# Four probability rows for tiles 0 to 3 of a causal attention layer, and output weights loaded in twelve parts

**Profile.** One profiled execution on the slowest core, in us unless ns is written; L12 is line 12 of the kernel. 1 busy time (PEld: TensorE's weight loads), 2 busy tenths in 40 slices (PEclk: granted clock), 3 DMA queues, 4 the chain that ended last, 5 costly groups with the idle time before them and its releaser, 6 DMA issues.

```text
span 759.1 us, 14805 instructions
## 1 busy us (share of the span) xinstructions
PE 658.7 (87%) x5082; PEld 473.3 (62%) x5082; DVE 562.9 (74%) x1210; ACT 448.4 (59%) x1213; POOL 308.1 (41%) x395
## 2 busy tenths in 40 slices
PE   5998997998773858689899899999999999999884
PEld 4555666697332547457567567767767776787663
DVE  4677775857355787879779779988888997987633
ACT  3774452333235666775785775866867677678311
POOL 2006775500575445537437437345523732310000
PEclk9998999799997979999999999999999999999997
DMA  9210801834129333333544554665657565665600
GB/s 321 78 53 31 306 1 53 274 116 146 35 65 224 84 92 67 71 67 81 98 88 95 100 93 98 127 114 97 135 106 121 124 132 121 146 142 131 113 7 8
DMA packets 220347, 82.67 MB, mean 109 GB/s; under 512 B 197265, under 2 KB 214517, under 8 KB 220272
## 3 DMA queue, kind: packets, MB, share of 16 engines
q1 hardware_dynamic: 218352, 78.61, 44.5%
q0 software_dynamic: 768, 2.06, 0.8%
q10 hardware_dynamic: 1152, 1.05, 0.4%
HBM read 29.30 MB, written 4.19 MB: 44 GB/s over the span
## 4 chain that ended last, share of the span: by engine, by line
PE 41%; DVE 18%; issue 11%; ACT 10%; DMA 9%; POOL 6%; SPq 3%; ACTq 0%; DVEq 0%; POOLq 0%
PE psum L647 39%; DMA arena<-arena 6%; ACT arena L1170 2%; DVE arena L1611 2%; DVE arena L1620 2%; DVE arena L1669 2%; SPq L615 2%; DVE arena L1346 1%; ACT arena L1181 1%; POOL arena L1906 1%; DVE arena L1628 1%; DMA x<-in_x 1%; ACT arena L1231 1%; SPq L594 1%; ACT consts L1202 1%
## 5 line engine op out<-in xcount | busy, mean ns | idle before, releaser
L647 PE MATMUL psum<-arena 128*128 128x128 f16 (+6 forms) x4598 | 610.7, 292 | 74.4 <-ACT arena L1170 14.4
L647 PEld LDWEIGHTS psum<-arena 128*128 128x128 f16 (+2 forms) x4598 | 418.2, 122 | 236.6 <-issue 76.9
L1181 ACT ACTIVATE arena<-arena 128x128 f16<-128x128 f32 (+7 forms) x128 | 99.5, 778 | 117.2 <-DVE arena L1616 91.3
L1620 DVE SCALAR_TENSOR_TENSOR arena<-arena 128x128 f16<-128x128 f32 (+7 forms) x128 | 114.1, 892 | 40.2 <-ACT arena L1181 38.9
L1611 DVE TENSOR_REDUCE arena<-psum 128x1 f32<-128x128 f32 (+7 forms) x128 | 95.0, 742 | 18.5 <-PE psum L647 18.4
L1170 ACT ACTIVATE arena<-psum,arena 128x128 f32<-128x128 f32 (+7 forms) x128 | 94.3, 736 | 11.7 <-DVE arena L1611 11.6
L1778 POOL TENSOR_SCALAR ln_t<-ln_mv 128x1 f32<-128x1 f32 (+1 forms) x28 | 7.6, 272 | 97.9 <-DVE ln_mv L1302 96.7
L1911 POOL TENSOR_TENSOR dtb<-arena,route 128x512 f16<-128x512 f32 x21 | 24.7, 1177 | 50.0 <-ACT route L1239 50.0
L1231 ACT ACTIVATE arena<-psum 128x128 f32<-128x128 f32 x160 | 41.6, 275 | 5.3 <-PE psum L647 5.3
L1906 POOL TENSOR_TENSOR arena<-arena 128x512 f32<-128x512 f32 x24 | 38.3, 1598 | 10.2 <-DVE arena L1669 9.6
L1780 POOL TENSOR_TENSOR arena<-arena,half_neg 128x4 f32<-128x4 f32 x40 | 41.1, 1027 | 3.3
(11 more groups left out here) (194 smaller groups left out, 813.9 us busy)
## 6 DMA issues: line engine op xcount, KB each, us to landing
arena<-in_W SPq DMA_DIRECT2D x16, 352.0 KB, 7.7
arena<-in_wqkv SPq DMA_DIRECT2D x20, 256.0 KB, 2.8
arena<-arena SPq DMA_TRANSPOSE x134, 3.2
arena<-in_W SPq DMA_DIRECT2D x8, 256.0 KB, 4.0
arena<-in_wo SPq DMA_DIRECT2D x1, 2048.0 KB, 10.9
arena<-in_wmod SPq DMA_DIRECT2D x3, 512.0 KB, 5.1
arena<-in_W_in SPq DMA_DIRECT2D x1, 1156.0 KB, 9.6
x<-in_x SPq DMA_DIRECT2D x2, 512.0 KB, 5.5
```

Of the source, the lines that this page charges most:

```text
L647: return nc.tensor.matmul(out, lhsT=lhsT, rhs=rhs, start=start, stop=stop)
L1181: ac(ph[:, n % 2, 0:keys(n)], pr[:, n % 2, 0:keys(n)], ACT.Copy, scale=rinv[:, n % 4:n % 4 + 1]).then_inc(p_hi, 1)
L1620: stt(ph[:, n % 2, keys(n):2 * keys(n)], pr[:, n % 2, 0:keys(n)], rinv[:, n % 4:n % 4 + 1], ph[:, n % 2, 0:keys(n)], ALU.mult, ALU.subtrac ...
```

**Timings so far.**

- median of 3 runs: 763.05 us (761.25 to 767.74)
- profiled execution: its own time, and its span: 760.94 us, 759.1 us
- busy: TensorE (PE), VectorE (DVE), ScalarE (ACT), GpSimd (POOL): 658.7, 562.9, 448.4, 308.1 us
- granted TensorE clock, mean over the span: 0.955
- first and last exponential of attention (L1170) start at: 228.5 us, 708.0 us

**Task.**

```python
# layer 1, x: (1, 1024, 256)
q = rope(layernorm(q)); k = rope(layernorm(k))       # 16 heads, 4 kv heads, 128 wide
scores = einsum("bhqd,bhkd->bhqk", q, k) / sqrt(128)
attn = softmax(where(causal, scores, -inf))
out = einsum("bhqk,bhkd->bhqd", attn, v)             # times sigmoid(gate)
x = x + ga * ((out * sigmoid(gate)) @ w_o.T)
h = silu(h @ w_gate) * (h @ w_up)                    # h: layernorm of x, modulated
x = x + gb * (sparsify_2to4(h) @ w_down)
```

**Change tried.** For heads below 64 (tiles 0 to 3) the rows `pr` and `ph` become four half-length rows in the same memory. For these heads scores and row maximum run 5 steps ahead in place of 4, and exponential and inverse 4 in place of 3; `split_hi` stays at 3 steps ahead, but comes ahead of ScalarE's other work of the step. From head 64 on everything stands as before. The output weights are loaded in twelve parts of 256 KB, one in every second step from -1 to 21, behind the transposes and the other SyncE work of the step.

```diff
--- before.py
+++ after.py
@@ -128,6 +128,7 @@
     7: {"PE": [("shout", 7)]}, 8: {"A": [("shout", 7), ("combine", 7)]},
 }
 SPLIT_AT = range(0, 16, 2)
+OUTPUT_PARTS_AT = range(-1, 23, 2)
 BESIDE = {
@@ -159,7 +160,9 @@
 }
 NHEADS = NT * HQ
-S_AHEAD, EXP_AHEAD, LO_AHEAD, PV_AHEAD = 4, 3, 2, 0
+SHORT = 4 * HQ
+S_AHEAD, EXP_AHEAD = (5, 4), (4, 3)
+HI_AHEAD, LO_AHEAD, PV_AHEAD = 3, 2, 0
 TILE_AT = {"stats": 2, "norm": 2, "rstd": 2}
@@ -168,7 +171,7 @@
     steps = [(None, FIRST)]
-    for n in range(-S_AHEAD, NHEADS + 2 * HQ):
+    for n in range(-S_AHEAD[0], NHEADS + 2 * HQ):
         t, h = divmod(n, HQ)
         works = {}
         for eng, placed in (BESIDE[h] if n >= 0 else {}).items():
@@ -202,6 +205,14 @@
     return n is not None and 0 <= n < NHEADS
+def due(n, ahead):
+    if n is not None and 0 <= n + ahead[0] < SHORT:
+        return n + ahead[0]
+    if n is not None and SHORT <= n + ahead[1] < NHEADS:
+        return n + ahead[1]
@@ -221,8 +232,9 @@
     jobs = []
     turns = 0
     for n, works in steps:
-        if n is not None and live(n + S_AHEAD):
-            jobs.append((("S", *head(n + S_AHEAD)), f"S{(n + S_AHEAD) % 2}"))
+        scored = due(n, S_AHEAD)
+        if scored is not None:
+            jobs.append((("S", *head(scored)), f"S{scored % 2}"))
         for at, work in enumerate(works.get("PE", ())):
             slots = ALL_SLOTS if n is None and at < 12 else MAIN_SLOTS
             if work[0] == "wo" and work[2]:
@@ -368,9 +380,12 @@
         v = v_words.bitcast(F16).rearrange("p (i v n) -> p i v n", i=NT, v=2)
         ffn_staged = [v_words[:, 2 * 512:3 * 512], v_words[:, 3 * 512:4 * 512]]
         qT = r.take(HQ * P).bitcast(F16).rearrange("p (v h t) -> p v h t", v=2, h=HQ)
-        pr = two(T)
+        pr_words = r.take(2 * T)
+        pr = pr_words.rearrange("p (b n) -> p b n", b=2)
+        pr_of = lambda n: pr_words.rearrange("p (b n) -> p b n", b=4)[:, n % 4] if n < SHORT else pr[:, n % 2]
         ph_words = r.take(2 * T)
         ph = ph_words.bitcast(F16).rearrange("p (b n) -> p b n", b=2)
+        ph_of = lambda n: ph_words.bitcast(F16).rearrange("p (b n) -> p b n", b=4)[:, n % 4] if n < SHORT else ph[:, n % 2]
         PT_words = r.take(3 * T)
         PT = PT_words.bitcast(F16).rearrange("p (b j t) -> p b j t", b=3, j=2 * NT)
         neg_w = r.take(P).rearrange("p (qk d) -> p qk d", qk=2)
@@ -589,10 +604,14 @@
             def load_output_weights():
                 for n in range(2):
                     load_ffn(n)
-                sp.dma_start(wo, wo_d.rearrange("(h p) n -> p h n", p=P)).then_inc(loaded["wo"], 16)
-                for j in range(4):
-                    sp.dma_start(wdown[:, 2 * j:2 * j + 2, :],
-                                 wdown_d.rearrange("(b p j) n -> j p b n", b=2, j=4)[j]).then_inc(loaded["wffn"], 16)
+            def load_output_part(j):
+                if j < 8:
+                    sp.dma_start(wo[:, 2 * j:2 * j + 2, :], wo_d.rearrange("(h p) n -> p h n", p=P)[:, 2 * j:2 * j + 2, :]
+                                 ).then_inc(loaded["wo"], 16)
+                else:
+                    sp.dma_start(wdown[:, 2 * j - 16:2 * j - 14, :],
+                                 wdown_d.rearrange("(b p j) n -> j p b n", b=2, j=4)[j - 8]).then_inc(loaded["wffn"], 16)
             def turn_p(n):
                 i, b = n // HQ, n % 3
@@ -601,7 +620,7 @@
                 elif n == 1:
                     turned(sp, 2)
                 sp.wait_ge(p_lo, n + 1)
-                sp.dma_start_transpose(PT[:, b, 0:2 * (i + 1), :], ph[:, n % 2, 0:2 * keys(n)]).then_inc(p_turned[b], 16)
+                sp.dma_start_transpose(PT[:, b, 0:2 * (i + 1), :], ph_of(n)[:, 0:2 * keys(n)]).then_inc(p_turned[b], 16)
             def turn_qk(work):
                 _, i, c = work
@@ -628,6 +647,8 @@
                         sp.dma_start(out_d[0, i * P:(i + 1) * P, :], x[:, i, :]).then_inc(stored, 16)
                 if n is None:
                     load_output_weights()
+                elif n in OUTPUT_PARTS_AT:
+                    load_output_part(OUTPUT_PARTS_AT.index(n))
             sp.wait_ge(stored, 16 * NT)
@@ -952,7 +973,7 @@
                     g = rest[0]
                     job = work[:2]
                     if i == 0 and g == 0:
-                        pe.wait_ge(loaded["wo"], 16)
+                        pe.wait_ge(loaded["wo"], 16 * 8)
                     ps = bank(job) if g else claim(job)
                     taken(pe, ("O", i, g))
                     for h in range(4 * g, 4 * g + 4):
@@ -987,8 +1008,9 @@
                     last.then_inc(is_filled(work), 1)
             for n, works in steps:
-                if n is not None and live(n + S_AHEAD):
-                    scores(n + S_AHEAD)
+                scored = due(n, S_AHEAD)
+                if scored is not None:
+                    scores(scored)
                 for work in works.get("PE", ()):
                     beside_pe(work)
                 if n is not None and live(n + PV_AHEAD):
@@ -1165,9 +1187,11 @@
                 i, h = head(n)
                 eng.wait_ge(maxed, n + 1)
                 landed(eng, ("S", i, h))
-                if n >= 2:
+                if n >= SHORT:
                     eng.wait_ge(p_lo, n - 1)
-                ac(pr[:, n % 2, 0:keys(n)], bank(("S", i, h))[:, 0:keys(n)], ACT.Exp, bias=nmax[:, n % 4:n % 4 + 1],
+                elif n >= 4:
+                    eng.wait_ge(p_lo, n - 3)
+                ac(pr_of(n)[:, 0:keys(n)], bank(("S", i, h))[:, 0:keys(n)], ACT.Exp, bias=nmax[:, n % 4:n % 4 + 1],
                    accum_out=rsum[:, n % 4:n % 4 + 1]).then_inc(is_drained(("S", i, h)), 1)
             def scale_sum(n):
@@ -1176,9 +1200,14 @@
             def split_hi(n):
                 eng.wait_ge(rinv_ready, n + 1)
-                if n >= 2:
+                if SHORT <= n < SHORT + 2:
+                    p_landed(eng, 2 * n - SHORT - 4)
+                    p_landed(eng, 2 * n - SHORT - 3)
+                elif n >= SHORT:
                     p_landed(eng, n - 2)
-                ac(ph[:, n % 2, 0:keys(n)], pr[:, n % 2, 0:keys(n)], ACT.Copy,
+                elif n >= 4:
+                    p_landed(eng, n - 4)
+                ac(ph_of(n)[:, 0:keys(n)], pr_of(n)[:, 0:keys(n)], ACT.Copy,
                    scale=rinv[:, n % 4:n % 4 + 1]).then_inc(p_hi, 1)
             def beside_act(work):
@@ -1264,13 +1293,17 @@
                     ac(hsT[:, 4 * g:4 * g + 4, :], ps.rearrange("p (h t) -> p h t", h=4), ACT.Copy).then_inc(is_drained(work), 1)
             for n, works in steps:
-                if n is not None and live(n + EXP_AHEAD):
-                    exponential(n + EXP_AHEAD)
-                    scale_sum(n + EXP_AHEAD)
+                powered = due(n, EXP_AHEAD)
+                if powered is not None:
+                    exponential(powered)
+                    scale_sum(powered)
+                halved = n + HI_AHEAD if n is not None else None
+                if live(halved) and halved < SHORT:
+                    split_hi(halved)
                 for work in works.get("ACT", ()):
                     beside_act(work)
-                if n is not None and live(n + EXP_AHEAD):
-                    split_hi(n + EXP_AHEAD)
+                if live(halved) and halved >= SHORT:
+                    split_hi(halved)
         @block.vector
@@ -1617,8 +1650,8 @@
             def split_lo(n):
                 eng.wait_ge(p_hi, n + 1)
-                stt(ph[:, n % 2, keys(n):2 * keys(n)], pr[:, n % 2, 0:keys(n)], rinv[:, n % 4:n % 4 + 1],
-                    ph[:, n % 2, 0:keys(n)], ALU.mult, ALU.subtract).then_inc(p_lo, 1)
+                stt(ph_of(n)[:, keys(n):2 * keys(n)], pr_of(n)[:, 0:keys(n)], rinv[:, n % 4:n % 4 + 1],
+                    ph_of(n)[:, 0:keys(n)], ALU.mult, ALU.subtract).then_inc(p_lo, 1)
             def gated(i, g):
                 job = ("O", i, g)
@@ -1746,10 +1779,11 @@
                     gated((n - 1) // HQ, (n - 1) % HQ // 4)
                 for work in works.get("A", ()):
                     beside_dve(work)
-                if n is not None and live(n + EXP_AHEAD):
-                    invert_sum(n + EXP_AHEAD)
-                if n is not None and live(n + S_AHEAD):
-                    row_max(n + S_AHEAD)
+                powered, scored = due(n, EXP_AHEAD), due(n, S_AHEAD)
+                if powered is not None:
+                    invert_sum(powered)
+                if scored is not None:
+                    row_max(scored)
                 for work in works.get("B", ()):
                     beside_dve(work)
```

**After the run.** The edit saved 0.55% of the run time.

The changed kernel takes 760.69 us (median of 20 runs, 755.0 to 766.01); the kernel before takes 764.32 us (median of 20, 761.25 to 771.17). The ratio is 0.9945, with a 95% interval from 0.9921 to 0.9968: 0.55%, or 4.2 us, faster. 749 us were forecast.

What follows compares the result with a forecast made beforehand. The prediction saw SyncE and DMA queues bounding the start, engines waiting for each other in tiles 0 to 3, and TensorE near full in tiles 4 to 7. It summed 763 - 7 - 8 + 1 = 749 us, range 739 to 759 us.

Steps and rivals of the forecast that it cites:

- The weights loaded ahead of the first steps: Start of attention: SyncE's issue of output weights costs 4 us late issue plus 4 us slow landing; 7 of 8 us counted.
- ScalarE's 25.9 us for the inverse: Tiles 0 to 3, 260 to 400 us: ScalarE's wait ahead of the high half for the same step's inverse mostly goes.
- VectorE's 12.7 us for the high half: Tiles 0 to 3, 260 to 400 us: VectorE's wait for ScalarE's high half mostly goes, as it is written earlier.
- TensorE gets 7 to 8 us back: Tiles 0 to 3: of about 12 us waiting for the exponential that frees a score bank, 7 to 8 us return.
- The score banks stay two: Tiles 0 to 3: with two score banks and VectorE about 80% busy, the rest becomes other waits.
- Tiles 4 to 7 keep their order and gain nothing: Tiles 4 to 7: order unchanged and TensorE near full, so no gain.
- the change of distance at head 64: At head 64: one step is left without scores, which may cost 1 us.
- The strongest way to the slower side: Twelve 256 KB parts ahead of transposes each cost TensorE about 1 us, new bank waits swallow the rest: about 768 us.

**Why the prediction was wrong: the gain came from a buffer it left out, and the run-ahead cost time.**

The direction was right; the size was not: 14 us were forecast, 4.2 us measured (ratio 0.9945, 0.9921 to 0.9968), and 760.69 us lie outside the range of 739 to 759 us. The main cause of the measured outcome is the difference of two effects of opposite sign. Four probability rows gain time, and the run-ahead (scores, exponential and inverse a step earlier, the high half ahead of ScalarE's other work) costs time. With four probability rows alone, at the old distances, in the old order and with the old loads, the kernel took 757.16 us, 0.9899 of before (0.9846 to 0.9952). With the four rows and the twelve parts but without the run-ahead it took 752.79 us, 0.9877 (0.9832 to 0.9922), while the whole change, beside it on the same chip, took 760.60 us, 0.9975 (0.9943 to 1.0006). So the rows bring about 1%, and the run-ahead takes 7.8 us back.

- *The weights loaded ahead of the first steps cost 8 us, of which 7 come back.* Mis-sized. With the twelve parts alone the kernel took 764.75 us, 0.9971 of before (0.9933 to 1.0008), about 2 us by the ratio. With no load of these weights at all the kernel before came to only 0.994 (0.9897 to 0.9983). The stall was real, and read rightly: the first transpose landed after 7.40 us, and after 2.35 us with the parts. Tile 0 took 55.2 us from the first low half to the seventeenth, in a second profile 53.0 us. But with the loads gone tile 0 took 50.0 us, and by head 64 the trace had lost those 5 us again (217.8 us against 218.1 us). A stall at the start isn't a term that can be added to the end: the steps behind it are held by other waits. One of them is in the traces: ScalarE waited 17.2 us for transposes to release a row in the kernel before, still 17.7 us with the parts alone, and 13.8 us with no such loads at all.
- *The stall has two ways out, and the change takes both.* The time from the first low half to the third fell from 11.7 us to 6.1 us with the parts alone, and to the same 6.1 us with the rows alone, the loads still in place and the first transpose still landing after 7.55 us. In the kernel before, the high half of head 2 had to wait until head 0's transpose released one of the two rows:

```profile
243.21 0.35 DVE L1620 SCALAR_TENSOR_TENSOR arena<-arena 128x128 f16<-128x128 f32 x1 [5.45 <-ACT arena L1181]
```

  This row of VectorE's timeline before is the low half of head 2, after 5.45 us of idling for that high half. Two cures of one wait don't add up; the forecast counted the loads' part in full and the rows' part not at all.
- *The rows were taken for a mere condition of the run-ahead.* This is the step that failed by omission. From 230 to 450 us ScalarE waited 17.2 us in eight pieces for a DMA transpose to release a row (18.5 us in the second profile of before); with four rows that wait is gone from the list, and heads 0 to 64 went from 218.1 to 209.6 us. Four rows `pr` came together with four rows `ph`, but the wait that vanished is the one for `ph`, which the transpose reads. It was not among the waits that the forecast read, which were those of the inverse and of the high half.
- *ScalarE's 25.9 us for the inverse and VectorE's 12.7 us for the high half mostly go, and TensorE gets 7 to 8 us back.* Their first half came true and the conclusion did not. In the changed order ScalarE waits for the inverse only once more, for 1.4 us, and VectorE's wait for the high half (13.2 us from 230 to 450 us without the run-ahead) is gone from its list. But ScalarE now stands at the head of its step for the row maximum: 54.4 us from 230 to 450 us, where without the run-ahead it stood 45.0 us for the inverse. The old order had this wait behind the step's other work, the new one has it ahead. That work comes later, and VectorE's waits for it grew from 7.1 to 14.3 us; in all, VectorE's waits for ScalarE fell a little, but they now stand ahead of work that frees projection banks and makes q and k. TensorE's wait for such a bank rose from 6.7 to 8.9 us. TensorE asks for scores a step sooner, while the transposes of q and k keep their place: its wait for them rose from 1.8 to 5.9 us, and its wait for the exponential only fell from 13.4 to 10.7 us (within heads 0 to 64 from 12.5 to 10.7 us). Where 7 to 8 us were to come back, 2 to 3 did. The forecast also spread this wait over 170 us of these tiles, and they take 218 us; a larger stretch would have made its gain larger still.
- *Where the cost of the run-ahead lies.* From head 0 to head 64 TensorE waited 37.0 us in place of 33.8 us and was busy 175.98 us in place of 173.25 us, which makes 5.9 of the 6.0 us between 213.1 and 207.1 us. The lead-in adds 0.9 us: from the last table load to the first low half it took 5.5 us without the run-ahead and 6.4 us with it. Together that is the 6.9 us between the two spans (750.7 and 757.6 us).
- *The clock, which the forecast left out.* The 2.7 us of more busy time are hardly more work: about as many matmuls ran (1494 and 1483), but the granted clock stood at its lower level of 1.2 GHz for 27.3 us of heads 0 to 64 with the run-ahead and for 20.5 us without it. Over the whole kernel its median was 0.952 in twelve runs of the change and 0.958 in the six without the run-ahead beside it. The rows' gain passes through it in the same way: the lower level held for 30.7 us in both profiles of the kernel before and for 23.9 us with the rows alone, where TensorE was busy 172.7 us in place of 175.7 us. Two profiles of the change itself differ as much, though (34.1 and 27.3 us), and no run holds the clock fixed. So how much of each effect is the clock's, and whether the longer waits bring it down, is not shown.
- The Trainium skill, page "PSUM — Partial Sum Buffer", section "Engine vs sequencer instructions", says that the queues of ScalarE, VectorE and GpSimd are strict FIFO. The trace agrees: in the 54.4 us in which ScalarE stood for the row maximum, the work behind the exponential in its order didn't overtake it, and VectorE waited 14.3 us for that work.
- *The score banks stay two, so the rest of TensorE's wait becomes other waits.* Other waits took its place, but not because of the two banks. With four score banks TensorE's wait for the exponential vanished, and its waits for VectorE and for DMA transposes grew; heads 0 to 64 took 212.8 us, as with two banks (213.1 and 215.2 us in two profiles of the change). The tempo of these tiles doesn't hang on the banks.
- *Tiles 4 to 7 keep their order and gain nothing, and the change of distance at head 64 may cost 1 us.* Right within what can be seen: heads 64 to 127 took 262.0 us before and 263.0 us in its second profile, 264.9 and 263.1 us in two profiles of the change. No 1 us for the change of distance shows either: heads 64 to 127 took 263.1 us with the run-ahead and 263.4 us without it.
- *The strongest way to the slower side was twelve parts delaying transposes.* It didn't happen: with the parts added to the four rows the time went from 0.9899 to 0.9877 of before, within the intervals. The time was lost by another road, the run-ahead.

What stays open: whether the greater distance or the earlier place of the high half costs more, as they were only taken out together; how much of either effect is the clock's; and how much the parts add to the rows (0.2%, less than either interval; one profile of each has heads 0 to 64 in 209.6 us without the parts and 207.1 us with them).

**What to carry to other kernels.**

Ask of each buffer in a chain who releases it: where a row is freed by a DMA transpose that lands 3 us later, a third and fourth row can be worth more than any reordering, and can be tried alone. Running further ahead is no gain in itself on an engine that takes its work in order. Here it moved the wait to the head of the step, in front of work that others need, and brought forward the need for inputs (q and k) whose place was unchanged. Don't add the gains of two changes that end the same stall, and don't add a stall at the start to the end of a program whose later steps are held by waits of their own.

**What the runs showed that was not expected.**

- The complete removal of 3 MB of loads, which had kept SyncE's queue busy for 7.35 us and made the first transpose of probabilities land after 7.40 us, was worth only 0.2 to 1.0% of the time in the kernel before, and 0.3 us in the trace by head 64.
- Single profiles of one kernel differ by 2 us in a stretch of 50 us (tile 0: 55.2 and 53.0 us; tile 1: 48.7 and 50.4 us) while the sum over 64 heads repeats to 0.4 us; of the changed kernel it did so to 2.1 us only (215.2 and 213.1 us). The stretches outside attention move as well: the same code ahead of attention put ScalarE's last table load at 225.8 us in one profile of the kernel before and at 228.6 us in the other. Differences of single tiles between two profiles say little by themselves.
